# Attention scores two rows ahead, loops of four rows, and early loads for the recurrence

### Which function is being tuned?

```python
zn = (z - mu) * rsqrt(var + EPS) * ln_scale + ln_bias
q, k, v = zn @ Wq, zn @ Wk, zn @ Wv          # per row: 256 positions, 4 heads of 32
g = sigmoid(zn @ Wg)
a = softmax(q k^T / sqrt(32) + zn @ Wb)      # 256 x 256 for each head, in each of 256 rows
x = x + ((g * (a v)) @ Wo)
...
Wx = layernorm(x) @ W.T
Wx = (Wx - mean(Wx)) * rsqrt(var(Wx) + BN_EPS) * gamma + beta    # over all 65536 positions
y_t = sigmoid(Wx_t + y_(t-1) @ V.T)          # steps within a segment
x = x + y
...
x = x + mixer(layernorm(x)); x = x + experts(layernorm(x))       # not touched
```

### What does the change do?

The row group of wx shrinks from eight to four, one wx buffer stands in place of two, and the attention loop now holds four rows (`U = 4`) between eight peeled rows at each end, so it has 60 passes. Scores of row k+2 are formed in body k, at the end of TensorE's order, and VectorE adds the bias for row k+1 in body k; ScalarE's exponents for row k+1 are spread over two bodies. The projections of queries and keys are split a body earlier. The order of GpSimd is changed likewise (not shown), and the wx product and its eviction move to the head of the next body, which adds one draining body. The statistics of 254 rows are aggregated before the last rows are done, and two are merged in. The wx scratch is laid out by block and row; the buffers for it and the constants are held from the start, and the first two blocks are loaded within the attention pass, most of them before its end.

```diff
-RG = 8
+RG = 4
...
-        wx = [sb(f"wx{u}", [P, SEG, RL]) for u in range(2)]
+        wx = sb("wx", [P, SEG, RL])
...
-        FIRST, LAST, LOOP0, LOOP1, U = -3, ROWS + 3, 16, 240, 16
+        FIRST, LAST, LOOP0, LOOP1, U = -3, ROWS + 4, 8, 248, 4
...
+        WARM_LOAD = LOOP1 + 2
+        EARLY = (WARM_LOAD - 2) // RG
+        MOST = ROWS - 2
...
-            start = (row - (RG - 1)) * (P // RG)
-            return wx_d[start:start + P, :] if isinstance(row, int) else wx_d[bass.ds(start, P), :]
+            start = row - (RG - 1)
+            rows = slice(start, start + RG) if isinstance(row, int) else bass.ds(start, RG)
+            return wx_d[:, :, rows, :].rearrange("p k r n -> p k (r n)")
+
+        def load_warm(sp, q, start, end):
+
+            src = wx_d[:, NBLK - WARM // BLK + q, start * RG:end * RG, :].rearrange("p r n -> p (r n)")
+            sp.dma_start(wxb[q][:, start:end].rearrange("p r s l -> p (r s l)"), src).then_inc(warm_in, 16)
         block = ctx.enter_context(nc.Block())
...
-                    i = (u - 2) % U // RG
-                    sp.dma_start(wx_rows(k - 2), wx[i][:].rearrange("p s l -> p (s l)")).then_inc(wx_out[i], 16)
+                    sp.dma_start(wx_rows(k - 3), wx[:].rearrange("p (k s) l -> p k (s l)", s=BLK)).then_inc(wx_out, 16)
+                if isinstance(k, int) and k == WARM_LOAD:
+                    sp.wait_ge(wx_out, 16 * EARLY)
+                    for q in range(WARM // BLK):
+                        load_warm(sp, q, 0, EARLY)
             pipeline(sp, body, FIRST - 1, LAST, LOOP0, LOOP1, U)
             for u in range(2):
                 sp.wait_ge(t1_out[u], 16 * ROWS // 2)
-                sp.wait_ge(wx_out[u], 16 * NRG // 2)
+            sp.wait_ge(wx_out, 16 * NRG)
+            for q in range(WARM // BLK):
+                load_warm(sp, q, EARLY, NRG)
+            sp.wait_ge(c_in, 48)
+            sp.wait_ge(warm_in, 16 * 2 * WARM // BLK)
...
+
+                if isinstance(k, int) and k == ROWS + 2:
+                    need(dve, wstat_s, k - 4)
                     settle(dve, passed_dve)
-                    for n in range(HEADS):
-                        for t in range(NT):
-                            last = dve.tensor_tensor_reduce(
-                                out=score[b][:, t, n, :], in0=psS[n][:, t * COLS:(t + 1) * COLS],
-                                in1=bias[:, t, n, :], scale=1.0, scalar=3e38, op0=ALU.add, op1=ALU.min,
-                                accum_out=least[b][:, t, n:n + 1])
-                        last.then_inc(score_s, 1)
+                    dve.bn_aggr(most[:], wx_stat[:, 0:MOST, :].rearrange("p r s -> p (r s)")).then_inc(rstat_s, 1)
+                if inside(k + 1):
+                    need(dve, s_mm, k + 2)
+                    need(dve, prob_s, k, HEADS)
+                    settle(dve, passed_dve)
+                    add_bias(0)
+                if inside(k - 1):
+                    copy_probs(2, k - 1, a)
+                if inside(k + 1):
+                    add_bias(1)
+                    add_bias(3)
+                    add_bias(2)
...
-                    copy_probs(0)
+                    copy_probs(1, k, b)
+                if inside(k - 4):
+                    need(dve, wx_s, k - 3)
+                    dve.bn_stats(wx_stat[:, bass.ds(k - 4, 1), :], wx_row((u - 4) % U)).then_inc(wstat_s, 1)
...
-                if inside(k - 3):
-                    need(dve, wx_s, k - 2)
-                    dve.bn_stats(wx_stat[:, bass.ds(k - 3, 1), :], wx_row((u - 3) % U)).then_inc(wstat_s, 1)
...
                 if inside(k):
-                    copy_probs(2)
-                if inside(k):
-                    need(dve, prob_s, k + 1, HEADS)
-                    need(dve, spread_s, k - 1)
-                    dve.reciprocal(rtotal[b][:], total[b][:]).then_inc(rtotal_s, 1)
-                if inside(k - 2):
-                    need(dve, yT_s, k - 1)
-                    need(dve, wx_mm, k - 3)
-                    dve.tensor_tensor(yTl[b][:], psA[:, 0:COLS], yTh[b][:].bitcast(F32), ALU.subtract
-                                      ).then_inc(yl_s, 1)
+                    copy_probs(3, k, b)
...
-            dve.bn_aggr(bn_sb[:, 0:2], wx_stat[:].rearrange("p r s -> p (r s)")).then_inc(wstat_s, 1)
+            few, whole = ROWS - MOST, ROWS * 1.0
+            dve.bn_aggr(rest[:], wx_stat[:, MOST:ROWS, :].rearrange("p r s -> p (r s)")).then_inc(rstat_s, 1)
...
+                if inside(k - 3):
+                    need(act, wx_mm, k - 2)
+                    need(act, wstat_s, k - 6)
+                    if (u - 3) % RG == 0:
+                        need(act, wx_out, k - 3, 16 // RG)
+                    act.activation(wx_row((u - 3) % U), psA[:, COLS:2 * COLS].rearrange("p (l s) -> p s l", s=SEG),
+                                   ACT.Identity).then_inc(wx_s, 1)
...
                 if inside(k):
-                    exponent(0)
-                    exponent(1)
+                    exponent(2, k, b)
...
                 if inside(k + 1):
+                    exponent(1, k + 1, a)
...
                 if inside(k):
-                    exponent(3)
+                    act.wait_ge(tr_mm, k * HEADS + TURNED[0])
+                    need(act, pv_mm, k - 1)
+                    act.activation(probT[b][:, 0].rearrange("p t q -> p (t q)"), psT[0][:],
+                                   ACT.Identity).then_inc(probTa_s, 1)
...
-                                   ACT.Identity).then_inc(wx_s, 1)
+                if inside(k + 1):
+                    exponent(3, k + 1, a)
+                    exponent(0, k + 1, a)
...
+                if inside(k - 3):
+                    need(pe, yl_s, k - 2)
+                    split3(pe, psA[:, COLS:2 * COLS], wt_h[:], wt_l[:], yTh[a][:], yTl[a][:]).then_inc(wx_mm, 1)
...
                 if inside(k + 2):
                     q = (u + 2) % 4
                     need(pe, zl_s, k + 3)
-                    if isinstance(k, int) and k < 2:
+                    if isinstance(k, int) and k < 3:
                         need(pe, qk_s, k + 2)
                         need(pe, vg_s, k + 1)
                     need(pe, wx_s, k - 2)
...
-                    transpose_probs(0)
-                if inside(k - 1):
-                    need(pe, og_s, k)
-                    for j in range(NT):
-                        last = pe.matmul(psO[:, j * P:(j + 1) * P], og[a][:, j * P:(j + 1) * P], wo_half[:],
-                                         start=True, stop=True)
-                    last.then_inc(out_mm, 1)
                 if inside(k + 1):
                     q = (u + 1) % 4
...
+                if inside(k - 1):
+                    need(pe, og_s, k)
+                    for j in range(NT):
+                        last = pe.matmul(psO[:, j * P:(j + 1) * P], og[a][:, j * P:(j + 1) * P], wo_half[:],
+                                         start=True, stop=True)
+                    last.then_inc(out_mm, 1)
                 if inside(k - 2):
...
-                if inside(k + 1):
-                    need(pe, qkl_s, k + 2)
-                    need(pe, score_s, k + 1, HEADS)
+                if inside(k):
+                    transpose_probs(3)
+                    transpose_probs(2)
+                if inside(k + 2):
+                    need(pe, qkl_s, k + 3)
+                    need(pe, score_s, k + 2, HEADS)
...
-                                last = pe.matmul(psS[h][:, ss], q_s[a][hs, ts], k_s[a][hs, COLS:2 * COLS],
+                                last = pe.matmul(psS[h][:, ss], q_s[b][hs, ts], k_s[b][hs, COLS:2 * COLS],
...
-                if inside(k):
-                    transpose_probs(3)
-                if inside(k - 2):
-                    need(pe, yl_s, k - 1)
-                    split3(pe, psA[:, COLS:2 * COLS], wt_h[:], wt_l[:], yTh[b][:], yTl[b][:]).then_inc(wx_mm, 1)
...
-                    if s == 0 or (q == 0 and s == 1):
-                        dve.wait_ge(wx_in[g][q % 2], n * NWX + q // 2 * 16 + 16)
+                    if s == 0 and q >= WARM_BLK:
+                        dve.wait_ge(wx_in[g][q % 2], n * NWX + (q - WARM_BLK) // 2 * 16 + 16)
...
-    wx_d = nc.dram_tensor("wx_scratch", [NRG * P, SEG * RL], F32, kind="Internal").ap()
-    with nc.sbuf_tensor("bn_sb", [P, 2], F32) as bn_sb:
+    wx_d = nc.dram_tensor("wx_scratch", [P, NBLK, ROWS, COLS // NBLK], F32, kind="Internal").ap()
...
+    with ExitStack() as held:
+        def kept(name, shape):
+            return held.enter_context(nc.sbuf_tensor(name, shape, F32))
+
+        bn_sb = kept("bn_sb", [P, 2])
+        wxb = [kept(f"wxb{i}", [P, NRG, BLK, RL]) for i in range(2)]
+        consts = [kept("vt_s", [P, P]), kept("ident_r", [P, P]), kept("gb", [P, 2])]
         norm_pass(nc, io, zt_d, bias_d)
```

(159 more changed lines are left out.)

55 lines of the change are left out of this document (17 added, 38 removed).

### What does the profiler show before the change?

The page is one execution under the profiler, slowest core; times in us unless marked ns, Lnnn a source line. Parts: engine busy times, 40 slices in busy tenths (PEclk is TensorE's granted clock), DMA queues, the critical chain, the costliest instruction groups (busy, mean ns, idle before and its releaser), DMA issues. The chain is left out here.

```text
span 4325.4 us, 114397 instructions
## 1 busy us (share of the span) xinstructions
PE 3635.9 (84%) x29084; PEld 2799.7 (65%) x29084; DVE 3450.0 (80%) x14320; ACT 3165.1 (73%) x10376; POOL 3043.9 (70%) x3979
## 2 busy tenths in 40 slices
PE   5679898888998888988898785688888888888888
PEld 3357676666676666766676564566666666666666
DVE  8869888888888888888888775587777777777777
ACT  7868787777887777877787652477676776777776
POOL 6658787777877777877786000588888887888886
PEclk7779999999999999999999897899999999999999
DMA  8842222222222222222221998011111111111111
GB/s 261 277 138 72 60 72 68 60 68 67 64 69 65 64 69 60 71 69 59 69 72 60 344 389 321 19 46 42 47 42 45 41 42 47 41 41 46 42 42 30
DMA packets 358753, 389.77 MB, mean 90 GB/s; under 512 B 21984, under 2 KB 296160, under 8 KB 354016
## 3 DMA queue, kind: packets, MB, share of 16 engines
q1 hardware_dynamic: 358112, 382.65, 28.2%
HBM read 213.75 MB, written 168.82 MB: 88 GB/s over the span
## 5 line engine op out<-in xcount | busy, mean ns | idle before, releaser
L559 ACT ACTIVATE prob<-score,least 128x256 f32<-128x256 f32 x2048 | 1019.9, 511 | 11.1 <-DVE least L494 9.8
L494 DVE CUSTOM_DVE_ANT_0 score<-psS,bias 128x256 f32<-128x256 f32 x2048 | 726.1, 420 | 53.7 <-issue 43.4
L625 PE MATMUL psT<-ident,prob 128*128 128x128 f32 x4096 | 606.2, 281 | 1.6 <-DVE probT L486 0.8
L1374 ACT ACTIVATE scaled<-psE,gate 128x128 f32<-128x128 f32 x2048 | 557.9, 397 | 54.3 <-POOL scaled L1162 25.7
L75 PE MATMUL psE<-ewh,xh_m 128*128 128x512 f32 x1024 | 448.5, 438 | 152.6 <-DVE acc L1299 80.8
L625 PEld LDWEIGHTS psT<-ident,prob 128*128 128x128 f32 x4096 | 448.2, 141 | 146.0 <-issue 100.2
L486 DVE COPY probT<-psT 128x512 f32<-128x512 f32 x768 | 521.4, 679 | 26.4 <-PE psT L625 6.8
L1400 ACT ACTIVATE xc<-t,bsc,rsc 128x128 f32<-128x128 f32 x512 | 204.1, 481 | 432.8 <-POOL bsc L1155 432.8
L1299 DVE SCALAR_TENSOR_TENSOR acc<-psE,gate,acc 128x128 f32<-128x128 f32 x1536 | 445.1, 342 | 0.0
L559 ACT ACTIVATION_READ_ACCUMULATOR prob<-score,least 128x1 f32 x2048 | 414.1, 202 | 0.0
L76 PE MATMUL psE<-ewl,xh_m 128*128 128x512 f32 x1024 | 405.9, 396 | 0.0
(11 more groups left out here) (196 smaller groups left out, 11263.3 us busy)
## 6 DMA issues: line engine op xcount, KB each, us to landing
wxb<-wx_scratch SPq DMA_DIRECT2D x40, 1024.0 KB, 12.4
x<-in_x SPq DMA_DIRECT2D x64, 512.0 KB, 4.6
zt_scratch<-zt SPq DMA_DIRECT2D x64, 512.0 KB, 5.1
zT<-zt_scratch SPq DMA_DIRECT2D x256, 128.0 KB, 2.6
x_t<-in_x SPq DMA_DIRECT2D x256, 128.0 KB, 2.6
t_scratch<-t SPq DMA_DIRECT2D x256, 128.0 KB, 1.8
wx_scratch<-wx SPq DMA_DIRECT2D x32, 1024.0 KB, 4.5
t1b<-t_scratch SPq DMA_DIRECT2D x64, 512.0 KB, 10.1
```

The costliest lines, as they stand in the source:

```text
L494: last = dve.tensor_tensor_reduce(out=score[b][:, t, n, :], in0=psS[n][:, t * COLS:(t + 1) * COLS], in1=bias[:, t, n, :], scale=1.0, scala ...
L559: last = act.activation(prob[b][:, t, n, :], score[b][:, t, n, :], ACT.Exp, bias=least[b][:, t, n:n + 1], scale=-1.0, accum_out=total[b][: ...
L625: last = pe.transpose(psT[n % 2][:, j * COLS + t * P:j * COLS + (t + 1) * P], prob[b][:, t, n, j * P:(j + 1) * P], ident[:])
L1374: last = act.activation(scaled[t // WID][:, t % WID, e, :], psE[i][:, 1, e * P:(e + 1) * P], ACT.Identity, scale=gate[b][:, t, 4 + e:5 + e])
```

### How long did it take before?

| | us |
|---|---|
| median of 3 runs (lowest to highest) | 4332.73 (4331.06 to 4334.54) |
| profiled execution / its span | 4327.2 / 4325.4 |
| TensorE matmul, busy | 3635.9 (84%) |
| VectorE, busy | 3450.0 (80%) |
| ScalarE, busy | 3165.1 (73%) |
| GpSimd, busy | 3043.9 (70%) |
| mean granted TensorE clock, as a share of full speed | 0.947 |

### What was predicted before the run?

Attention was taken as bound by TensorE, VectorE and ScalarE, all close under the row's length. From 4333 us: -125 rows, +195 turns, -12 seam, -30 recurrence, +4 draining row gave 4365 us, range 4225 to 4480.

### Did it help?

New time over old: 0.9663, so faster.

The kernel after takes 4185.28 us (median of 4 runs, 4183.21 to 4189.66) against 4331.9 us for the kernel before, measured beside it: a ratio of 0.9663, 95% interval 0.9646 to 0.9679. It is 147 us faster; 4365 us had been predicted. The profiled execution spans 4181.4 us against 4325.4.

What follows compares the result with a forecast made beforehand.

Steps and rivals of the forecast that it cites:

- The bound: In the attention stage, TensorE, VectorE and ScalarE (539.9, 500.7, 473.1 of 600 us busy) all lie close under the row's length.
- The ordinary row: Attention rows without a turn: waits inside a row removed, 7.77 to 7.25 us on some 248 rows, -125 us.
- The turns: Attention loop cut from 16 rows to 4: 60 turns at 5 us for 14, 300 against 105 us, +195 us.
- The rival in the prediction: Attention turns: lead of two rows leaves one wait, 3.16 us a turn; sum near 4255 us; chance of faster 0.39.
- The seam and the recurrence: Attention-recurrence seam: aggregation, constants, first wxb waits mostly go, -12 us; recurrence: fewer, longer wx loads, fewer waits, -30 us.
- The draining row: End of attention: one more draining row, +4 us.

### Why was the prediction wrong?

The prediction said 4365 us, slower by 32, with a range of 4225 to 4480; the kernel came out at 4185 us, 147 us faster and below the range. The step that failed is the price of the loop's turns: 195 us were added for them, and in their place 101 us went. The main cause of the measured gain is the new order on the engines, which takes the idle time and some busy time of TensorE out of a row: an ordinary row of attention went from 7.77 to 7.01 us, about 193 us over the rows. A further 101 us came from the shorter loop, whose turns cost next to nothing, and 165 us of both were given back to a wait that a single buffer brings.

**The bound: right.** It was said that TensorE, VectorE and ScalarE all lie close under the row's length. In three ordinary rows after the change TensorE is busy 21.00 of 21.00 us, VectorE 20.06, ScalarE 19.80.

**The ordinary row: right in direction, mis-sized.** The step put it at 7.25 us, a gain of 125 us. It measured 7.01, a gain of 193. In eight rows without a turn the kernel before kept TensorE busy 58.41 of 62.20 us, 7.30 us a row and 0.47 idle, so a row of 7.25 is about what is left when the idle time goes. It did go, and beyond that TensorE's busy time fell to 7.00 us for the same matmuls, which the step had no term for. That the order did it, and not the loop, is shown: with the old order and a loop of four rows the rows stayed at 7.78 us. The idle part is located: with four transposes moved out from between the wx product and the next projections, TensorE waited for ScalarE's eviction of wx in every row again, stood 0.42 us a row, and the row went from 7.01 to 7.46 us. By the order of the code those transposes can stand there because the scores are two rows ahead and their exponents are ready; being two rows ahead was not tried by itself. For the busy part, the other 0.3 us, there is only an observation: weight loads ahead of the transposes and of the output product waited 3.3 and 2.0 us in those eight rows before, and such waits are absent from three ordinary rows after. No run tested it.

**The turns: the step that failed.** The prediction kept a price for each turn, put it at 5 us because TensorE is nearly full, and set 60 such turns against 14 at 7.5 us: +195 us. (The two idle times of TensorE from which it took the 5 us, 3.16 and 2.68 us, add up to 5.84.) The 13 slow rows vanished instead, a gain of 101 us, so this term alone was off by 296 us. By these runs, what a turn of the old loop paid for was loading instructions: the kernel before loads 0.53 MB of them in 200 us of attention, the kernel after none. With a body of 16 rows in the new order the traffic came back, and the row at a turn took 11.87 us, 4.86 over an ordinary one; with a body of four rows in the old order traffic and slow rows were both gone. In the kernel before the loads also come thickest at a turn, nine packets in the 18 us around it against 44 in 200 us. So loading and slow turns went together in every kernel tried, though the profile names nothing that TensorE waited for in its idle time at a turn. The 5 us was near the price of a turn in the new order, but only of a body whose instructions are loaded again, and a body of four rows is not such a one.

The rival in the prediction was that forming the scores two rows ahead would leave only one of these two idle times, 3.16 us a turn. With a 16-row body in the new order that is borne out in part: one long idle time of 2.83 us, and a turn of 4.86 us where the old order paid 7.78. But it is not why the turns vanished: a four-row loop has no slow turns in the old order, one row ahead, and a 16-row loop has them in the new. The trace of the kernel before held the clue, in the instruction queues of its DMA view.

In the old order with four-row passes, the row at a turn took 7.81 us against 7.77 for the others. The Trainium skill, "Advanced Engine Details and Errata", section Control Flow Timing, gives a branch about 51 ns and a compare-and-branch about 108 ns. The runs are in line with it: the branch itself is cheap.

**What the sum left out: the single buffer.** One wx buffer in place of two is in the diff, and the prediction gave it no term. ScalarE's eviction of every fourth row waits for the store of the last four, 2.2 us, and TensorE with it; with some slow matmuls these rows are 2.71 us longer than the others, 165 us in all. With two buffers of two rows in the same space the kernel took 4030.4 us, 155 us less, so the wait is the single buffer's and not the turn's, which falls on as many rows.

**The seam and the recurrence: right in direction, with a cost missed.** The two terms were -12 us for the seam between attention and recurrence and -30 for the waits for loads in the recurrence. From the last eviction of wx to the mixer's first load 28.8 us went: 4.3 up to the first activation of the recurrence (16.5 us before, 12.2 after) and 24.4 behind it (289.3 and 264.9). The aggregation did not leave the seam (7.02 us there, 7.09 before); what went is the four staggered waits for the first wx loads and some of the later ones (VectorE's waits for wx in the recurrence: 21.5 us against 32.9). Not foreseen was that the early load of 8 MB would hold up the loads of the last rows, one row of 27.4 us, 20 us lost; without the early load that row took 10.6 us, but the recurrence started 20.8 us later behind the last row, and the kernel took 4183.8 us, no different. The early load itself therefore gains nothing here. That the length of the runs counts is shown only in the other direction: reading wx in runs a quarter as long made the recurrence 75 us longer.

**The draining row.** The +4 us was for one more body at the end. The drain there shrank by 1.6 us, so that step did not hold. The time before the first row grew by 4.9 us, which brings the sum near the forecast by luck; its cause stays open, and with only the old kernel's loop and groups of rows shortened the first row came 3.3 us later too.

The 12 us that the mixer lost, with its code unchanged, stay open; no run addressed them.

### What carries over to other kernels?

Before pricing a loop's turn, look whether the instruction queues carry traffic while the loop runs: if they do, a shorter body can take the cost of a turn away, however many more turns there are; where they carried none, in the four-row loops here, a turn was nearly free. When several engines are nearly full, look for the one that still waits in each row and for work, ready early enough, to put into that wait. Count buffers as carefully as instructions: a single buffer put the landing of its store on the path once for each filling here, and two halves in the same space avoided it.

### What did the runs show of the hardware that had not been expected?

The loop body of four rows ran without any instruction traffic (none from 1300 to 1500 us), and that of 16 rows loaded instructions again all through the pass (0.53 MB in those 200 us in the old order, 0.49 MB in the new); where between them the limit lies was not tried. The instruction queues moved 7.12 MB over the span of the kernel before and 2.36 MB over that of the kernel after.

A wait of little over 2 us cost TensorE either about that wait alone or some 1.5 us more, by the clock that followed: in the kernel after, 49 of the 61 rows that wait for the store take 9.4 us in the mean and 12 take 10.9. One row of each kind (the windows view, the clock behind the engines' columns):

```profile
1221.60:1232.40 10.80, 8.68 (x93) 6.65 (x87) 6.88 (x29) 6.91 (x25) 6.30 (x11) 0.84 0.31 86
1253.40:1262.90 9.50, 7.31 (x95) 5.94 (x89) 6.95 (x29) 6.86 (x26) 6.36 (x12) 1.00 0.37 100
```

TensorE waited 2.12 us in the first row and 2.19 in the second; matmuls behind the wait took 0.41 us in the first, 0.28 in the second. With 0.42 us of idle time in each ordinary row, from the transposes moved, the slow kind went from 12 of 61 such rows to 50 of 61; with the 16-row loop it was 41 of 61. What decides between the two stays open.
